# Scales of the relation walk kept in a PSUM bank, and one-hots of the matrix fill made by GpSimd

**Trace summary.** One profiled execution on the slowest core, in us unless ns is written; L12 is line 12 of the kernel. 1 busy time (PEld: TensorE's weight loads), 2 busy tenths in 40 slices (PEclk: granted clock), 3 DMA queues, 4 the chain that ended last, 5 costly groups with the idle time before them and its releaser, 6 DMA issues. The chain is left out here.

```text
span 11178.8 us, 168009 instructions
## 1 busy us (share of the span) xinstructions
PE 7937.1 (71%) x33251; PEld 5848.5 (52%) x33252; DVE 7409.1 (66%) x14155; ACT 1583.1 (14%) x4852; POOL 4658.4 (42%) x4765
## 2 busy tenths in 40 slices
PE   0888869788888777775666655976664796666488
PEld 0788869667666444441344434654442565444256
DVE  2233346667764777770388877978887796888688
ACT  0222211222221000000111101111110111111011
POOL 1677710688882000000177750037774004777200
PEclk9999999899998555556699977979996897999698
DMA  6222241111113222227455563125555303555520
GB/s 24 52 58 58 58 49 38 31 35 36 36 35 19 83 83 83 83 83 305 162 137 137 137 114 70 30 74 137 137 137 101 62 28 98 137 137 137 97 44 23
DMA packets 1413037, 947.03 MB, mean 85 GB/s; under 512 B 916254, under 2 KB 1276695, under 8 KB 1412434
## 3 DMA queue, kind: packets, MB, share of 16 engines
q0 software_dynamic: 184960, 458.42, 18.9%
q1 hardware_dynamic: 1131794, 427.96, 16.2%
q10 hardware_dynamic: 96192, 59.54, 1.7%
HBM read 697.23 MB, written 248.11 MB: 85 GB/s over the span
## 5 line engine op out<-in xcount | busy, mean ns | idle before, releaser
L846 PE MATMUL ps<-rows,ohT 128*128 x7040 | 2181.5, 450 | 1380.8 <-DMA gx<-table_g,gi 660.8
L631 POOL DMA_INDIRECT gx<-table_g,gi x2640 | 2501.8, 948 | 801.9 <-issue 728.0
L846 PEld LDWEIGHTS ps<-rows,ohT 128*128 128x128 f32 x7040 | 1449.0, 248 | 1951.5 <-DMA gx<-table_g,gi 972.7
L1135 PE MATMUL ps<-work,oh 128*128 128x273 f32 (+1 forms) x7040 | 1778.4, 408 | 347.9 <-DVE oh L650 338.8
L1135 PEld LDWEIGHTS ps<-work,oh 128*128 128x128 f32 x7040 | 1340.5, 227 | 784.8 <-issue 436.5
L616 POOL COPY gi<-src_i 128x16 int32 (+1 forms) x280 | 64.8, 231 | 3953.0 <-POOLq L510 3900.6
L1611 PE MATMUL ps<-oh 128*128 128x196 f32 x2352 | 1072.9, 603 | 343.3 <-DVE oh L1595 342.7
L631 POOL DMA_INDIRECT gx<-table_r,gi x880 | 1158.7, 1317 | 261.8 <-issue 228.4
L735 DVE TENSOR_TENSOR work<-gx,ps 128x768 f32<-128x768 f32 x660 | 629.8, 954 | 731.7 <-PE ps L848 730.9
L1341 PE MATMUL ps<-work,oh 128*128 128x272 f32 x3520 | 961.1, 431 | 193.5 <-DVE work L1261 193.0
L1100 DVE TENSOR_TENSOR work<-rows,xl 128x1024 f32<-128x1024 f32 (+1 forms) x880 | 871.5, 990 | 323.0 <-DMA xl<-xs_g 147.1
(11 more groups left out here) (304 smaller groups left out, 8575.3 us busy)
## 6 DMA issues: line engine op xcount, KB each, us to landing
big<-dense_d SPq DMA_DIRECT2D x96, 784.0 KB
dense_d<-big SPq DMA_DIRECT2D x588, 98.0 KB
dense_d<-big ACTq DMA_DIRECT2D x588, 98.0 KB
gx<-table_g,gi POOLq DMA_INDIRECT x2640
xs_g<-gx SPq DMA_DIRECT2D x660, 64.0 KB
xl<-xs_g SPq DMA_DIRECT2D x660, 64.0 KB, 1.8
rows<-dense_d SPq DMA_DIRECT2D x48, 784.0 KB
type_d<-work SPq DMA_DIRECT2D x220, 96.0 KB
```

The costliest lines, as they stand in the source:

```text
L631: pool.indirect_dma_start(m.gx[:, u, k, 0:w], None, table, bass.IndirectOffsetOnAxis(m.gi[:, odd, u * K + k:u * K + k + 1].bitcast(U32), 0 ...
L846: ins = nc.tensor.matmul(to, turned, rows, start=True, stop=not adds)
L1135: ins = nc.tensor.matmul(sums(u), m.oh[:, u, k, :], rhs(u % 2)[:, k, :], start=(k == 0), stop=(k == K - 1))
```

**Old kernel.**

| what | value |
|---|---|
| median of 3 executions | 11181.7 us (11179.84 to 11182.36) |
| the profiled execution's own time | 11180.74 us |
| its span | 11178.8 us |
| mean granted TensorE clock | 0.837 of full speed |
| busy: PE, DVE, POOL, ACT | 71%, 66%, 42%, 14% of the span |
| relation walk | about 2027 to 3462 us of the span |
| matrix fill | about 3620 to 5036 us of the span |

**Computes.**

```python
x = h[src]; y = h[dst]; c = w_comp[etype]
msg = jnp.einsum('eb,ebo->eo', c, jnp.einsum('ei,bio->ebo', x, weight))
a = jnp.tanh(jax.nn.relu(jnp.sum(x_hat * y_hat, axis=-1) / scale))
nei = jax.ops.segment_sum(a[:, None] * msg, dst, num_segments=N)
```

```python
for _ in range(num_layers):
    msgs = w * X[col]
    X = jax.ops.segment_sum(msgs, row, num_segments=n)
```

**Modification.** In the relation walk the tile ac goes; the scaled base weights are written to, and read from, the second bank of psT, under the name scales. In the fill, the high one-hots are made by GpSimd. GpSimd first copies the four keys of a turn to a small tile (numbers), waits for that copy, and makes each one-hot when the matmul of the visit four before has been made, since that frees the slot. A new semaphore, high, tells TensorE, which now waits for hot and for high; hot is now raised by the spot.

```diff
-    m.ac = sb("ac", [P, 2, K, NBASE])
...
+    scales = m.psT[:, 1, 0:2 * K * NBASE].rearrange("p (n k b) -> p n k b", n=2, k=K)
...
-                nc.vector.tensor_tensor(m.ac[:, half, :, :], m.type_in[:, slot, :, D:TYPE_W],
+                nc.vector.tensor_tensor(scales[:, half, :, :], m.type_in[:, slot, :, D:TYPE_W],
                                         m.a1[:, half, 2, :].unsqueeze(2).to_broadcast([P, K, NBASE]), ALU.mult
                                         ).then_inc(s("ac"), 1)
...
-                                        m.ac[:, half, :, :].unsqueeze(3).to_broadcast(shape),
+                                        scales[:, half, :, :].unsqueeze(3).to_broadcast(shape),
                                         xs(slot).unsqueeze(2).to_broadcast(shape), ALU.mult).then_inc(s("rhs"), 1)
...
                 nc.vector.tensor_scalar(spots[:, u, :], m.iota_row[:, :], m.v_key[:, bass.ds(v, 1)],
-                                        m.v_w[:, bass.ds(v, 1)], ALU.is_equal, ALU.mult)
-                nc.vector.tensor_scalar(his[:, u, :], m.hi_no[:, :], m.v_hi[:, bass.ds(v, 1)], None, ALU.is_equal
-                                        ).then_inc(s("hot"), 1)
+                                        m.v_w[:, bass.ds(v, 1)], ALU.is_equal, ALU.mult).then_inc(s("hot"), 1)
...
+        @block.gpsimd
+        def _(pool):
+            numbers = m.lin[:, 0, 0:RING]
+
+            def body(i, u):
+                v = i * RING + u
+                if not u:
+                    need(pool, s("high"), v)
+                    nc.gpsimd.tensor_copy(numbers, m.v_hi[:, bass.ds(v, RING)]).then_inc(s("numbers"), 1)
+                    pool.wait_ge(s("numbers"), i + 1)
+                need(pool, s("made"), v - RING + 1)
+                pool.sem_inc(s("place"), 1)
+                nc.gpsimd.tensor_scalar(his[:, u, :], m.hi_no[:, :], numbers[:, u:u + 1], None, ALU.is_equal
+                                        ).then_inc(s("high"), 1)
+            groups(pool, body, turns)
...
                 pe.wait_ge(s("hot"), v + 1)
+                pe.wait_ge(s("high"), v + 1)
                 need(pe, s("summed"), v - RING + 1)
```

**After the run.** Change in run time: -3.6%.

The changed kernel takes 10,774.0 us (median of four runs, 10,764.1 to 10,782.9) against 11,180.8 us of before on the same chip (four runs): a ratio of 0.9637, 95% interval 0.9621 to 0.9654. The forecast was 10,783 us. The profiled execution took 10,782.9 us, with a span of 10,781.0.

A forecast was written before the change was run, and what follows sets the result against it. Both stages were taken as chain-bound: the walk by POOL's gather issues, held up inside L1261, the fill by spot, matmul and add. 11180.7 us less 298 (walk) and 100 (fill) gave 10,783 us; range 10,700 to 10,960.

The forecast's parts named there:

- The walk: Relation walk: L1261 stops blocking POOL's gather issues, so a group takes 5.10 us instead of 6.46; gain 298 us.
- The zero for L1252 and L1261: Walk: writing L1252's output to PSUM and reading L1261's input from there were each counted at no extra time.
- The rival of another bound in the walk: Walk: POOL, the DVE-PE loop and PE hinder each other, a group takes 5.5 us; 88 us go, 10,871; chance 12%.
- the prediction's 4.9 for the loop: Walk: the loop between DVE and PE needs 4.9 us per group, just under POOL's 5.10.
- The fill: Fill: with high one-hots off DVE the turn falls from 4.82 to 4.48 us over 294 turns; gain 100 us.
- Spot to weight load without the high one-hot: Fill's chain: spot start to hot falls from 0.58 to 0.34 us, twice per turn, -0.47 us.
- The extra wait of PE: Fill: one more wait ahead of each weight load, 51 ns, twice per turn on the chain, +0.10 us.
- The loop's edge, add to spot: Fill's chain at the loop's branch: add to the next spot takes 0.65 us, counted as unchanged.
- POOL's one-hot: Fill: GpSimd's high one-hot of 196 columns taken at 0.45 us, between 0.30 and 0.71.
- the prediction's own rule: Fill: POOL's time beyond 0.42 us delays one spot per turn, beyond 0.65 two; 0.03 us at 0.45, 0.35 at 0.71.
- The rival in which the spot waits for GpSimd: Fill: POOL's one-hot takes 0.7 us or more, turn 4.8 to 5.1 us, total 10,877 to 10,965; chance 15%.
- The rival of the clock: Fill: PE's gaps shrink and its clock rises, 1.17 us becoming about 0.67 twice per turn; 294 us more, 10,489; chance 5%.

The follow-up runs named there:

- The walk's half alone: Kernel before, with only the scaled weights moved to PSUM and both one-hots of the fill left on VectorE: 10,912.7 us, ratio 0.974.
- the fill's half alone: Kernel before, with only the high one-hots moved to GpSimd and the scaled weights left in SBUF: 11,079.2 us, ratio 0.9889.
- the split: Kernel before, both inputs in SBUF, with L1261 made as two instructions of 1,024 columns each: 11,108.4 us.
- the swapped inputs: Changed kernel with L1261's two inputs exchanged, the PSUM operand second: 10,777.9 us.
- the iota in PSUM: Changed kernel with the spots reading their counting row from a PSUM bank, copied there at the start of the fill: 10,777.8 us.
- add two visits behind: Changed kernel with VectorE's add in the fill following the spot of two visits later instead of the next: 10,573.1 us, ratio 0.9436.

**Why the prediction was right, and where it was off.**

**The walk (298 us forecast, 305 measured).** The step held as it was put: the issues inside L1261 fell from 1.90 to 0.94 us, the group of the walk from 6.53 to 5.13 us (6.46 and 5.10 taken), and the mean to 962 ns (near 960 said). The walk's half alone, with the gain, and the fill's half alone, without it, show whose it is; the split and the swapped inputs show that what counts is an instruction with two SBUF inputs, and its length. The Trainium skill, SBUF — State Buffer, section Who interferes with whom, reports tensor_tensor as not stalling DMA issue and infers that descriptors need only the write side; 1317 against 962 ns measure the opposite for indirect gathers whose indices lie in SBUF. Its other clause there, that two SBUF inputs contend with a GpSimd instruction that reads SBUF, agrees. The zero for L1252 and L1261 held: medians of 226 ns for L1252, where it took 218 into SBUF, and 2292 for L1261, where it took 2293.

**The rival of another bound in the walk** did not come, but it is near: with a quarter of POOL's issues taken away a group still takes 4.897 us, as the prediction's 4.9 for the loop says.

**The fill (100 us forecast, 117 measured).** The sum was near the mark because of terms that were off in both directions, and so partly by luck. Step by step:

- Spot to weight load without the high one-hot: -0.24 twice forecast. The visit with an undelayed spot shows it: 0.71 to 0.48, -0.23.
- The extra wait of PE: +0.10 forecast, nothing measured. The weight load starts 0.12 to 0.13 us after the spot's end (4000.57 to 4000.69, 4002.77 to 4002.90), as it did behind the high one-hot. POOL's one-hot for a visit has ended 1.7 to 1.9 us before its spot starts (the first at 3999.72 belongs to the spot at 4002.42), so the wait for high is over before hot comes; that this is why it costs nothing was not tested apart.
- The loop's edge, add to spot: counted as unchanged, 0.65 before and 0.55 after, -0.10. Why was not tested.
- POOL's one-hot: 0.45 us taken, 0.71 as the upper bound, 0.771 measured: the bound itself was too low. By the prediction's own rule (time beyond 0.42 delays one spot, beyond 0.65 two) that would have cost 0.35 + 0.12 = 0.47 us per turn. What it cost is 0.14, on one spot.

The last is the step that failed, and it failed twice, with opposite signs. The price was taken from AFFINE_SELECT, about 0.9 ns per column. The three widths here take 527, 656 and 771 ns for 98, 147 and 196 columns, (771 - 527) / 98 = 2.5 ns per column and some 0.28 us besides. And the rule let the spot wait from its start until POOL's end, and then run. The trace says otherwise: the spot at 4000.09 has POOL's first one-hot beside it until 3999.72 + 0.77 = 4000.49, and it ends at 4000.57, 0.08 us later. An undelayed spot takes 0.34 us, so all but some 0.08 us of its work lay beside POOL's instruction. A spot that starts 0.37 after POOL is then delayed by 0.77 - 0.37 - 0.26 = 0.14; the one at 4002.42, 0.50 after POOL's start, by 0.01, and it has 0.35. The spot at 4000.74 did not wait at all: it starts 0.27 us after POOL's second one-hot (4000.47, 0.81 us long) and has its usual 0.34 us, with its end 0.20 us ahead of that one's end. There it is POOL's instruction that is longer, 0.81 where the others take 0.77:

```profile
4000.47 0.81 POOL L1615 TENSOR_SCALAR oh<-gx,lin 128x196 f32<-128x196 f32 x1
```

So lying beside POOL's instruction does not by itself make a spot wait, and what decides it stays open. That the iota in PSUM removes the 0.48 (no spot above 0.411) shows that it is the spot's input in SBUF over which they meet. The Trainium skill, in the section named above, has tensor_scalar in a two-port mode and GpSimd exclude each other for a whole instruction: that three of the four spots of a turn end only behind the other's end agrees; that the whole of a spot has to lie outside the other's time does not, least of all at 4000.74.

**The rival in which the spot waits for GpSimd** had its condition met (0.7 us or more) and its time wrong: 4.8 to 5.1 us per turn was said, 4.41 came. Two of the prediction's own signs of being wrong are in the trace: POOL's TENSOR_SCALAR above 0.7 us, and a spot longer than 0.35 us with POOL busy beside it. What they cost was smaller than it had worked out.

**The rival of the clock** stayed out in the changed kernel, at 0.50 throughout, but its price was about right: 1.0 us per turn was worked out, 0.89 measured. It was one small step away: with a quarter of POOL's columns taken off, the clock rose within the fill and stayed up to its end.

**What to carry to other kernels.**

Where GpSimd issues indirect gathers beside a long VectorE instruction with two SBUF inputs, look in the order of time for issues that start inside it; here one small operand moved to PSUM freed them all. Work given to GpSimd is priced from its own kind of instruction, and what it costs VectorE depends on where the two overlap, so try giving away some of it and not all: here, with add two visits behind, two visits of four beat four, none and one. When a stage stands at the lower clock, a further small shortening may be worth far more than itself (here 0.11 us per turn, and 0.89 more with the clock), so measure one step beyond the change.

**What was not expected of the hardware.**

- The granted clock changed its level inside one loop, and not in one way: with 147 columns, 136 us of the fill at 0.50 and the rest at 1.00, with turns of 4.30 and 3.41 us; with 98 columns nearly all at 1.00, with one return to 0.50 for 17 us; with add two visits behind and all high one-hots on GpSimd, up and down, some 31 us at 0.50 and 14 at 1.00, at the same turn. The changed kernel, with turns of 4.41 us, stayed at 0.50 for all of its 1,295 us. What decides when it rises was not settled.
- A VectorE tensor_scalar beside one of GpSimd's lost less than the overlap: a spot that started 0.37 us after a GpSimd instruction of 0.77 us ended 0.08 us after that one's end, and one that started 0.27 us after did not wait at all.
- GpSimd's tensor_scalar with a compare took 2.5 ns per column on 128 partitions, nearly three times its AFFINE_SELECT.
- With add two visits behind and both one-hots on VectorE the turn was 3.485 us, with one of four high one-hots on GpSimd 3.64 (3.56 where the clock was 1.00), with two 3.131 and with four 3.697: the order is not monotonic in the work moved.
